# A decoder on eight cores: output projection one round later in the wide self-attention, shorter lags in the feed-forward

**Trace summary.** The page is one execution under the profiler, slowest core; times in us unless marked ns, Lnnn a source line. Parts: engine busy times, 40 slices in busy tenths (PEclk is TensorE's granted clock), DMA queues, the critical chain, the costliest instruction groups (busy, mean ns, idle before and its releaser), DMA issues. The chain is left out here.

```text
span 1075.1 us, 43958 instructions; the slowest of 8 cores (1070.0 to 1075.1 us)
## 1 busy us (share of the span) xinstructions
PE 915.8 (85%) x17485; PEld 715.2 (67%) x17489; DVE 882.0 (82%) x1977; ACT 769.0 (72%) x1877; POOL 729.3 (68%) x824
## 2 busy tenths in 40 slices
PE   3799999999999999867999999999977664997885
PEld 3687777777777777745766767676752222885774
DVE  2688898888888898748999999999974998763794
ACT  2566777777776666427989989989858974884673
POOL 2577888888887787629878777777746514893342
PEclk9899999999999999987999999999998996998898
DMA  6610000000000000000101000000000000000000
GB/s 148 171 24 4 2 4 3 4 2 4 3 4 3 4 3 3 2 12 23 25 22 25 22 24 24 22 23 23 23 2 1 1 1 1 2 3 1 3 4 21
DMA packets 38831, 18.68 MB, mean 17 GB/s; under 512 B 16291, under 2 KB 38118, under 8 KB 38630
## 3 DMA queue, kind: packets, MB, share of 16 engines
q1 hardware_dynamic: 38196, 15.79, 6.0%
q10 hardware_dynamic: 434, 0.07, 0.0%
HBM read 15.32 MB, written 0.52 MB: 15 GB/s over the span
## 5 line engine op out<-in xcount | busy, mean ns | idle before, releaser
L860 POOL TENSOR_TENSOR sa_sc<-sa_sc,sa_rs 128x1024 f32<-128x1024 f32 x64 | 121.8, 1903 | 70.0 <-DVE sa_rs L786 70.0
L661 PE MATMUL sa_misc<-w_h,sa_oT 128*128 128x128 f32 x1024 | 129.7, 280 | 32.4 <-ACT sa_oT L721 32.4
L661 PEld LDWEIGHTS sa_misc<-w_h,sa_oT 128*128 128x128 f32 x1024 | 119.2, 191 | 43.0 <-ACT sa_oT L721 43.0
L854 POOL TENSOR_TENSOR sa_sc<-sa_sc,sa_mx 128x1024 f32<-128x1024 f32 x64 | 122.8, 1919 | 14.9 <-DVE sa_mx L775 10.4
L1486 POOL TENSOR_TENSOR ca_sc<-ca_sc,ca_mx 128x1024 f32<-128x1024 f32 x64 | 121.7, 1901 | 7.0 <-DVE ca_mx L1418 7.0
L707 ACT ACTIVATE sa_sc<-sa_sc 128x1024 f32<-128x1024 f32 x64 | 67.7, 1057 | 66.4 <-POOL sa_sc L854 66.4
L618 PE MATMUL sa_qq<-sa_xT,w_a_wq 128*128 128x128 f16 x1536 | 110.2, 223 | 0.1
L618 PEld LDWEIGHTS sa_qq<-sa_xT,w_a_wq 128*128 128x128 f16 x1536 | 98.8, 102 | 1.2 <-issue 0.3
L700 ACT ACTIVATE sa_qT<-sa_qq 128x512 f32<-128x512 f32 x128 | 76.8, 600 | 27.9 <-PE sa_qq L618 27.7
L1509 POOL TENSOR_TENSOR ca_kz<-ca_kT,w_constant 128x512 f32<-128x512 f32 x64 | 66.7, 1043 | 43.5 <-ACT ca_kT L1345 43.1
L1413 DVE TENSOR_TENSOR ca_sc<-ca_ss,ca_mask 128x1024 f32<-128x1024 f32 x64 | 78.0, 1219 | 7.9 <-PE ca_ss L1282 7.4
(11 more groups left out here) (310 smaller groups left out, 2474.2 us busy)
## 6 DMA issues: line engine op xcount, KB each, us to landing
ca_contextT<-in_ctx_dram SPq DMA_DIRECT2D x64, 64.0 KB, 2.0
w_x<-in_x_dram SPq DMA_DIRECT2D x7, 512.0 KB, 9.5
ca_mask<-in_mask_BxSxS_ff_dram SPq DMA_DIRECT2D x64, 32.0 KB, 1.8
w_h<-in_L_attn_Wq_dram SPq DMA_DIRECT2D x1, 512.0 KB
w_h<-in_L_attn_Wout_dram SPq DMA_DIRECT2D x1, 512.0 KB
raw_x_wq<-in_L_xattn_Wq_dram SPq DMA_DIRECT2D x1, 512.0 KB
raw_x_wk<-in_L_xattn_Wk_dram SPq DMA_DIRECT2D x1, 512.0 KB
raw_x_wv<-in_L_xattn_Wv_dram SPq DMA_DIRECT2D x1, 512.0 KB
```

The source lines that it names most:

```text
L661: last = pe.matmul(y_psum_at, oT[:, s, c, :], k["a_wo"][:, c, :], start=c == 0, stop=c == 7)
L854: pool.tensor_tensor(v, v, bcast(mx[:, t % 2, :], 2, S), ALU.subtract).then_inc(shifted, 1)
L860: pool.tensor_tensor(v, v, bcast(rs[:, t % 2, :], 2, S), ALU.mult).then_inc(prob_done, 1)
```

**Starting point.**

| what | value |
|---|---|
| time, median of 3 runs | 1074.48 us (1074.02 to 1074.94) |
| the profiled execution, its time | 1076.9 us |
| its span on the slowest core | 1075.1 us (the eight cores: 1070.0 to 1075.1) |
| busy over the span | TensorE 85%, VectorE 82%, ScalarE 72%, GpSimd 68% |
| busy in 200 to 300 us (wide self-attention, 15 rounds) | TensorE 93.3, VectorE 88.6, ScalarE 73.4, GpSimd 83.7 us |
| busy in 840 to 860 us (feed-forward) | TensorE 13.4, VectorE 19.3, ScalarE 18.4, GpSimd 11.2 us |
| feed-forward, GpSimd's clip of a 128x512 group; its step to integers | 614 ns; 1489 ns |
| feed-forward, VectorE a group: three hidden pieces; largest magnitude | 2.06 us; 1.74 us |
| feed-forward, ScalarE's scaling of a group of x; a silu piece; a unit of keys | 710 ns; 685 ns; 687 ns |

**Reference program.**

```python
x = x + L0_attn(layernorm(x))           # wide self-attention: 16 heads of 64, one shared key/value head,
                                        # relative position bias, causal; all 64 tiles on each core
x = x + L0_xattn(layernorm(x), ctx)     # narrow cross-attention, all 64 tiles on each core
x = x + L0_ffn(layernorm(x))            # below; its scales are maxima over ALL tokens
x = x + L1_attn(...); x = x + L1_xattn(x, ctx); x = x + L1_ffn(...)   # own 8 tiles only

def L0_ffn(x):                           # I = 352
    xq = fake_quant(x)                   # scale = sigmoid(clip_x) * max|x| / 127; round; clip to -128..127
    hidden = silu(xq @ wq_gate.T) * (xq @ wq_up.T)
    return fake_quant(hidden) @ wq_down.T   # scale from max|hidden| over all tokens
```

**Modification.** Wide self-attention: the output projection moves from lag 7 to lag 8 on TensorE, and the residual and the copy of x that feeds it one round later too, with the counts in the waits raised by one. On ScalarE the exponent comes behind the copy of the transposed tile, and the copy of the outcome (`outT`) behind the copies of keys and values and of the second half of the queries.

Feed-forward: scaling and rounding of x goes from ScalarE to GpSimd, and the step to integers has a second operation. The lags fall from 5 to 2. Four units of keys and values run ahead of the groups, the rest is spread otherwise. The largest magnitude is taken by two instructions in place of one. In the own second group two of the three pieces of the hidden values are quantised by GpSimd. ScalarE asks early for silu's and exp's function.

```diff
@@ wide self-attention
-                    after(pe, x_done, t, 6)          # turn
+                    after(pe, x_done, t, 7)
...
-                    pe.wait_ge(kv_done, min(t + 5, NT))      # output
-                    pe.wait_ge(xlo_done, min(t + 6, NT))
+                    pe.wait_ge(kv_done, min(t + 6, NT))
+                    pe.wait_ge(xlo_done, min(t + 7, NT))
...
-                skewed(pe, NT, [(4, scores), (2, turn), (3, queries(0)), (7, attend), (3, key_value), (3, queries(1)), (7, output)], 8)
+                skewed(pe, NT, [(4, scores), (2, turn), (3, queries(0)), (7, attend), (3, key_value), (3, queries(1)), (8, output)], 8)
...
-                skewed(act, NT, [(1, apply), (5, exponent), (2, turned), (3, queries(0)), (2, reorder), (7, outT), (3, key_value), (3, queries(1)),
+                skewed(act, NT, [(1, apply), (2, turned), (5, exponent), (3, queries(0)), (2, reorder), (3, key_value), (3, queries(1)), (7, outT),
                                  (0, weights_parts)], 8)
...
-                skewed(dve, NT, [(7, turn_probs), (0, measure), (0, aggregate), (8, residual), (6, sums), (2, xT_low), (6, invert), (4, bias),
+                skewed(dve, NT, [(7, turn_probs), (0, measure), (0, aggregate), (9, residual), (6, sums), (2, xT_low), (6, invert), (4, bias),
...
-                skewed(pool, NT, [(0, rsqrt), (6, normalise), (7, copy_x), (4, shift), (0, weights_parts)], 8)
+                skewed(pool, NT, [(0, rsqrt), (6, normalise), (8, copy_x), (4, shift), (0, weights_parts)], 8)
@@ feed-forward
         def units_of(g):
-            return 2 if g < 3 else 3 if g == 3 else 1
+            return 2 if g in (3, 6, 9, 12) else 1
+        EARLY = 4
+        BY_POOL = ((1, 1), (1, 2))
...
-                    dve.tensor_reduce(amax[:, g:g + 1], HT[:, :, hidden_at(g)], AX.XY, ALU.max,
-                                      apply_absolute_value=True).then_inc(measured, 1)
+                    dve.tensor_reduce(amax[0:96, 1, g:g + 1], HT[0:96, 2, hidden_at(g)], AX.X, ALU.max, apply_absolute_value=True)
+                    dve.tensor_reduce(amax[:, 0, g:g + 1], HT[:, 0:2, hidden_at(g)], AX.XY, ALU.max, apply_absolute_value=True).then_inc(measured, 1)
...
-                skewed(dve, NG, [(5, hidden(0)), (5, hidden(1)), (5, hidden(2)), (6, largest)], 4)
+                skewed(dve, NG, [(2, hidden(0)), (2, hidden(1)), (2, hidden(2)), (3, largest)], 4)
...
+                def rounded(g, s):
+                    after(pool, q_done, g, 4)
+                    pool.tensor_scalar(xr[:, s, :], group_of(H, g), sinv[:, 0:1], MAGIC, ALU.mult, ALU.add).then_inc(r1, 1)
...
-                    pool.tensor_scalar(xq[:, s, :], xr[:, s, :], MAGIC, None, ALU.subtract).then_inc(q_done, 1)
+                    pool.tensor_scalar(xq[:, s, :], xr[:, s, :], -MAGIC, 1.0, ALU.add, ALU.mult).then_inc(q_done, 1)
...
-                skewed(pool, NG, [(1, clipped), (1, integers)], 4)
+                def late(n, g, c):   # three steps of one piece of the hidden values of the own second group
...
+                skewed(pool, NG, [(0, rounded), (0, clipped), (0, integers)], 4)
+                pool.wait_ge(scales[1], 4)
+                pool.wait_ge(t_psum, NG)
+                for n, (g, c) in enumerate(BY_POOL):
+                    late(n, g, c)
...
-                skewed(pe, NG, [(3, turn), (4, products(0)), (0, keys_values), (4, products(1)), (4, products(2))], 4)
+                for unit in range(EARLY):
+                    key_value_unit(unit)
+                skewed(pe, NG, [(2, products(0)), (2, products(1)), (1, turn), (2, products(2)), (2, keys_values)], 4)
...
-                    act.activation(xr[:, s, :], group_of(H, g), ACT.Copy, bias=MAGIC, scale=sinv[:, 0:1]).then_inc(r1, 1)
...
+                act.activation(spare[:, :], k["f_clip"][:, 0:1], ACT.Silu)
+                for unit in range(EARLY):
+                    key_value_unit(unit)
                 act.wait_ge(scales[0], 5)
-                skewed(act, NG, [(0, scaled), (3, turned), (0, keys_values), (4, silu)], 4)
+                skewed(act, NG, [(1, turned), (2, silu), (2, keys_values)], 4)
+                act.activation(spare[:, :], k["f_clip"][:, 0:1], ACT.Exp)
```

More of the change, by code:

```diff
@@ L597, in key_value @@
                     pe.wait_ge(xlo_done, min(t + 2, NT))
-                    after(pe, x_done, t, 5)
+                    after(pe, x_done, t, 6)
                     for n, (a, b) in enumerate(PARTS):
@@ L1543, in ffn @@
         identb = sb("identb", [P, P], BF16)
-        amax = sb("amax", [P, NG])
+        amax = sb("amax", [P, 2, NG])
+        spare = sb("spare", [P, 1])
         top = sb("top", [P, 2])
@@ L1573, in ffn @@
         d1, d2, dq_done, y_psum, scaled_down, x_done = sem("clip_high"), sem("rounded_down"), sem("quantised_down"), sem("y_psum"), sem("scaled"), sem("x")
+        late_steps, late_done = sem("late_steps"), sem("quantised_late")
         def hidden_at(g):
@@ L1588, in units_of @@
         def units_of(g):
-            return 2 if g < 3 else 3 if g == 3 else 1
-        first_unit = [sum(units_of(f) for f in range(g)) for g in range(NG + 1)]
+            return 2 if g in (3, 6, 9, 12) else 1
+        EARLY = 4
+        BY_POOL = ((1, 1), (1, 2))
+        first_unit = [EARLY + sum(units_of(f) for f in range(g)) for g in range(NG + 1)]
         last_units = range(min(first_unit[NG], UNITS), UNITS)
@@ L1631, in clip @@
                     for c, (f0, fn) in enumerate(FCH):
+                        if (g, c) in BY_POOL:
+                            continue
                         dve.tensor_scalar(hr[0:fn, s, c, :], HT[0:fn, c, cols], sinv[0:fn, 1:2], QMAX, ALU.mult, ALU.min).then_inc(d1, 1)
@@ L1648, in _ @@
                 dve.tensor_reduce(top[:, 0:1], k["largest_x"][:, :], AX.X, ALU.max).then_inc(top_done, 1)
+                dve.memset(amax[:, 1, :], 0.0).then_inc(zeroed, 1)
                 dve.wait_ge(e_done, 1)
@@ L1657, in _ @@
                 dve.wait_ge(scales[0], 5)
-                skewed(dve, NG, [(5, hidden(0)), (5, hidden(1)), (5, hidden(2)), (6, largest)], 4)
+                skewed(dve, NG, [(2, hidden(0)), (2, hidden(1)), (2, hidden(2)), (3, largest)], 4)
                 dve.wait_ge(measured, NG)
-                dve.tensor_reduce(top[:, 1:2], amax[:, :], AX.X, ALU.max).then_inc(top_done, 1)
+                dve.tensor_reduce(top[:, 1:2], amax[:, :, :], AX.XY, ALU.max).then_inc(top_done, 1)
                 scale_steps(1)
@@ L1681, in integers @@
                     after(pool, t_psum, g, 4)
-                    pool.tensor_scalar(xq[:, s, :], xr[:, s, :], MAGIC, None, ALU.subtract).then_inc(q_done, 1)
-                pool.memset(HT[96:P, 2, :], 0.0).then_inc(zeroed, 1)
-                pool.wait_ge(zeroed, 1)
-                skewed(pool, NG, [(1, clipped), (1, integers)], 4)
+                    pool.tensor_scalar(xq[:, s, :], xr[:, s, :], -MAGIC, 1.0, ALU.add, ALU.mult).then_inc(q_done, 1)
+                def late(n, g, c):
+                    fn = FCH[c][1]
+                    s = g % 2
+                    pool.tensor_scalar(hr[0:fn, s, c, :], HT[0:fn, c, hidden_at(g)], sinv[0:fn, 1:2], MAGIC, ALU.mult, ALU.add).then_inc(late_steps, 1)
+                    pool.wait_ge(late_steps, 2 * n + 1)
+                    pool.tensor_scalar(hr[0:fn, s, c, :], hr[0:fn, s, c, :], MAGIC + QMAX, MAGIC - QMAX - 1.0, ALU.min, ALU.max).then_inc(late_steps, 1)
+                    pool.wait_ge(late_steps, 2 * n + 2)
+                    pool.tensor_scalar(hq[0:fn, s, c, :], hr[0:fn, s, c, :], -MAGIC, 1.0, ALU.add, ALU.mult).then_inc(late_done, 1)
+                    pool.wait_ge(late_done, n + 1)
+                pool.wait_ge(scales[0], 5)
+                skewed(pool, NG, [(0, rounded), (0, clipped), (0, integers)], 4)
[3 more added lines that the diff above has]
+                    late(n, g, c)
             @block.tensor
@@ L1742, in down @@
                 def down(g, s):
-                    after(pe, dq_done, g, per=3)
+                    pe.wait_ge(dq_done, 3 if g == 0 else 3 * OG - len(BY_POOL))
+                    if g > 0:
+                        pe.wait_ge(late_done, len(BY_POOL))
                     for n in range(GROUP):
@@ L1760, in _ @@
             def _(act):
-                def scaled(g, s):
-                    after(act, q_done, g, 4)
-                    act.activation(xr[:, s, :], group_of(H, g), ACT.Copy, bias=MAGIC, scale=sinv[:, 0:1]).then_inc(r1, 1)
                 def turned(g, s):
```

**Predicted.** TensorE was taken to pace the wide self-attention's rounds and VectorE the feed-forward's groups. From 1074.5 us, 2.5 us came off for the self-attention and 6.5 us for the feed-forward, giving 1065.5 us, range 1056 to 1073.

**Outcome.** Faster: a run takes 3.6% less time than it did.

| | before | after |
|---|---|---|
| time, median of 4 runs | 1074.53 us (1074.02 to 1074.94) | 1036.38 us (1035.25 to 1038.47) |
| ratio after/before, 95% interval | | 0.9644 [0.9629, 0.966] |
| span on the slowest core of the profiled execution | 1075.1 us | 1036.7 us |
| TensorE busy in 200 to 300 us | 93.3 us | 100.0 us |
| last residual of the wide self-attention, slowest core | 465.2 us | 430.5 us |

What follows compares the result with a forecast made beforehand.

Steps and rivals of the forecast that it cites:

- the value products wait as much: Wide self-attention: exponent's new place ends the reordered copy about 0.43 us later, delaying value products equally; 0.40 us a round given back.
- the wait itself, 0.45 us: Wide self-attention: TensorE idles 0.45 us a round ahead of the output projection; one round later, that wait goes.
- What the projection waits for: Wide self-attention: the output projection waits for keys, values and outcome that ScalarE copies.
- The price of one more round: Wide self-attention, tail: the extra round costs 1 us.
- Feed-forward: 6.5 us forecast: Feed-forward: shorter ramp, group costs and GpSimd's help at the end sum to 6.5 us less, all on the path.
- The ramp: Feed-forward, before VectorE's groups: short lags bring the first hidden piece at about 816.5 instead of 823.4 us, 7 us less.
- The groups: Feed-forward: each group stays near 3.9 us; two largest-magnitude instructions and rounds with two key units cost perhaps 1.5 us together.
- The end: Feed-forward's end: GpSimd takes two of six pieces of 0.9 us off VectorE, about 1 us less.

**Why the prediction was wrong.**

**Main cause.** The output projection waited 0.6 us in each round of a stage in which TensorE sets the pace; that wait is gone and nothing takes its place. Rounds went from 6.66 to 6.06 us, the wide self-attention ended 34.7 us earlier, and with the self-attention's edits alone the kernel took 1040.8 us, 0.9681 of before. The forecast was 1065.5 us, the measurement 1036.4 us.

**The step that failed: "the value products wait as much".** The prediction took away the wait and gave back 0.40 us a round, because the exponent now stands between the transposed tile and its reordered copy, for which the value products were said to wait. They don't in steady running. The reordered copy has lag 2 and the value products have lag 3, so they read the copy of the round before. In the changed kernel they start 0.31 us before the copy of the same round ends. The 0.13 us that lay between the two in the trace before was read as a dependency and was none. Over 57 rounds the 0.40 us are 23 us of the miss. With the exponent alone put back in its old place the kernel took 1040.6 us, some 4 us more and not less; why it took more is not shown.

**A term that was sized too small: the wait itself, 0.45 us.** The row of the matmul gives 0.45 us, the row of the weight load in front of it 0.59 us, and the round became 0.60 us shorter. The matmul's figure counts from the modelled end of the twelve products before, 0.83 us after their start, while in a stream without a wait the next group begins 0.68 us after that start. The Trainium skill (TensorE: Matmul & The Clock Gate, Step-by-step: what each phase is for) says that the drain of one matmul overlaps the fill of the next, so that a stream is spaced by its columns alone; the traces agree, as the next group begins at 0.68 us and not at the modelled 0.83 us. The missing 0.15 us a round are 9 us of the miss. 0.60 us over the 57 rounds between the ramp and the tail is 34 us.

**What the projection waits for was read rightly.** The prediction named keys, values and outcome together as what the projection waits for. With only the projection one round later the kernel took 1072.0 us and the wait of 0.59 us stayed; with only ScalarE's new order it took 1140.0 us, in rounds of 7.84 us. So both halves are needed. The trace named the outcome as releaser in the kernel before, but the copy of keys and values ended last, at 256.70 us, 0.06 us before the projection's weights; the outcome's had ended at 256.42 us.

**The price of one more round was nothing that can be seen.** One microsecond was put down for it. With only the projection one round later, rounds still of 6.66 us, the last residual came at 462.1 us as before (medians of eight cores).

**Feed-forward: 6.5 us forecast, 3.3 us in the trace.** Four terms make up the 3.3 us.

- The ramp: 7 us forecast, and the time from the scales to the first hidden piece fell from 14.36 to 7.72 us, 6.64 us less. That this fits is in part luck. GpSimd's step to integers took 0.62 us and not up to 1.49, but the first transpose then began 1.3 us after the integers were ready (775.95, 777.24 us), behind the products of the four early units of keys and values, which TensorE ran from 772.51 to 777.31 us.
- The scales themselves were ready 1.2 us sooner, which the forecast had not counted.
- The groups: 1.5 us forecast, 3.6 us measured. The second largest-magnitude instruction brings 1.1 us (0.07 us a group), three waits for silu bring 1.9 us (0.64 us each: 4.57 us for a group instead of 3.93), and the wait ahead of the second group 0.5 us (1.81 instead of 1.29 us).
- The end had the wrong sign: handing two of six pieces to GpSimd was to save 1 us, and the stretch from the top of all groups to the last write of x grew from 9.76 to 10.75 us. Of this, 0.4 us are VectorE's quantising, 5.61 us instead of 5.22, and 0.6 us the second group's down products, which took 1.46 us at a granted clock of 0.50 (the lower level, 1.2 GHz) instead of 0.88 us at 0.86.

**Why GpSimd's help at the end helped nobody.** While GpSimd quantised its pieces, VectorE's steps took 826 and 714 ns (medians) instead of 478 and 427 ns. With GpSimd left idle there they were 479 and 426 ns again, and six pieces took 5.22 us where four had taken 5.61. That run shows that GpSimd's work is the cause of the longer steps. The Trainium skill (SBUF — State Buffer, Who interferes with whom) says that VectorE's `tensor_scalar` in a 2-port mode and GpSimd contend for one pair of ports, and that whoever comes second is blocked for the whole instruction; the longer steps agree with it, though no run here separates ports from other causes. GpSimd's work is not needed for the lower clock: with GpSimd idle the slowest core's last down products ran at 0.50 as well, after TensorE had idled 2.3 us ahead of the first group's and 0.8 us between the two. The whole kernel took 1036.1 us against 1036.4; 0.4 us are too few to be told in these times. What decides the clock there stays open.

**What to carry to other kernels.**

- Price a wait of TensorE by the spacing of weight loads, with and without it, and not by the idle time in front of the matmul. Multiply by the rounds: 0.6 us in a stage of 64 rounds was 34 us.
- Before a copy is called a dependency, subtract the lags. In a skewed schedule two instructions next to each other often belong to different tiles; and where a wait has several conditions, compare the end of each with the start of the waiter, as the releaser named can be the wrong one.
- A consumer that moves one round later gains only when every condition that it keeps is met earlier too. Here one half alone gave nothing, and the other alone made the kernel 6% slower.

**What the runs showed of the hardware.**

- GpSimd's step to integers (128x512, float32 to bf16) took 1489 ns as one operation (subtract) and 620 ns as two (add, then multiply by 1.0). Both are tensor-scalar instructions on data of the same shape and types.
- In the kernel before, a VectorE instruction on 128x2 elements took 1.57 us while GpSimd cleared 32x2048 elements (806.29 us, 1.80 us long); this on all eight cores. After the change, without that clearing, it took 0.17 us. The two run side by side in these rows of before:

```profile
806.29 1.80 POOL L1684 MEMSET ff_hidden<- 32x2048 f32 x1 [2.30 <-POOLq L170]
...
806.54 1.57 DVE L1650 TENSOR_SCALAR ff_sig<-ff_sig 128x2 f32<-128x2 f32 x1
```

The scales were ready 1.2 us sooner after the change, and this is where from. The instruction ended with the clearing, at 808.1 us. That looks like a block until the other's instruction is over, but no run separates this from other causes.
